# Turning the attention probabilities with VectorE blocks and transfers instead of TensorE transposes

**Profile.** The page is one execution under the profiler, slowest core; times in us unless marked ns, Lnnn a source line. Parts: engine busy times, 40 slices in busy tenths (PEclk is TensorE's granted clock), DMA queues, the critical chain, the costliest instruction groups (busy, mean ns, idle before and its releaser), DMA issues.

```text
span 2697.5 us, 61313 instructions
## 1 busy us (share of the span) xinstructions
PE 2570.3 (95%) x20258; PEld 2137.7 (79%) x20258; DVE 2101.4 (78%) x4083; ACT 1782.9 (66%) x6186; POOL 891.0 (33%) x527
## 2 busy tenths in 40 slices
PE   7899999999999999999999999999999999977665
PEld 6788888888888888888888888888888888865554
DVE  5977878777787787877877778777787787875887
ACT  4666666666666666666666666666666666665988
POOL 2133333223233233322323333323232233122877
PEclk9999999999999999999999999999999999988888
DMA  5545545445454454444545445445454454587997
GB/s 218 191 163 184 179 165 191 165 174 188 163 192 166 180 186 168 180 172 167 196 163 183 169 179 194 164 174 181 165 189 166 181 191 155 195 317 309 413 420 286
DMA packets 154767, 538.26 MB, mean 200 GB/s; under 512 B 17554, under 2 KB 50322, under 8 KB 107666
## 3 DMA queue, kind: packets, MB, share of 16 engines
q1 hardware_dynamic: 154514, 534.87, 53.3%
HBM read 425.75 MB, written 109.05 MB: 198 GB/s over the span
## 4 chain that ended last, share of the span: by engine, by line
PE 88%; DVE 3%; ACT 3%; ACTq 2%; issue 2%; POOL 0%; DMA 0%; SPq 0%; DVEq 0%; POOLq 0%
PE bank L541 79%; PE bank L592 8%; ACT bnT L1523 2%; ACTq L1507 2%; ACTq L1523 1%; PE bank L1419 1%; DVE prob L1049 1%; PE bank L1458 0%; DVE prob L1032 0%; DVE x_in L1588 0%; DVE table_area L1604 0%; ACT prob L873 0%; DMA prob<-wqT 0%; DVE abs_max L1060 0%; DVE neg_max L1055 0%
## 5 line engine op out<-in xcount | busy, mean ns | idle before, releaser
L873 ACT ACTIVATE prob<-prob,neg_max 128x128 f32<-128x128 f32 x2024 | 783.1, 395 | 7.8 <-DVE abs_max L1060 7.8
L497 POOL TENSOR_TENSOR norm<-norm,constants 128x1 f32<-128x1 f32 x125 | 68.5, 548 | 1402.0 <-DVE norm L1104 1402.0
L873 ACT ACTIVATION_READ_ACCUMULATOR prob<-prob,neg_max 128x1 f32 x2024 | 392.7, 194 | 0.0
L487 POOL TENSOR_TENSOR moments<-moments,conv 128x1024 f32 x122 | 296.2, 2428 | 233.7 <-ACT conv L920 208.1
L859 ACT ACTIVATE qk<-bank 128x512 f32<-128x512 f32 x256 | 152.6, 597 | 319.5 <-PE bank L541 319.5
L1032 DVE SCALAR_TENSOR_TENSOR prob<-bank,adj_in 128x512 f32<-128x512 f32 x508 | 314.4, 682 | 10.2 <-PE bank L541 10.2
L1049 DVE TENSOR_TENSOR prob<-prob,inv_sum 128x2048 f32<-128x2048 f32 x126 | 291.0, 2309 | 4.3
L1055 DVE TENSOR_REDUCE neg_max<-prob 128x16 f32<-128x2048 f32 x127 | 289.4, 2279 | 0.0
L1060 DVE TENSOR_REDUCE abs_max<-prob 128x16 f32<-128x2048 f32 x127 | 289.3, 2278 | 0.0
L473 POOL TENSOR_TENSOR xT_lo<-xT_in,xT_hi 128x1024 fp32r<-128x1024 f32 x62 | 274.8, 4432 | 5.0
L866 ACT ACTIVATE probT<-bank 128x512 f32<-128x512 f32 x504 | 260.3, 612 | 12.1 <-PE bank L592 12.1
(11 more groups left out here) (179 smaller groups left out, 5912.4 us busy)
## 6 DMA issues: line engine op xcount, KB each, us to landing
expert_hi<-expert_hi_scratch SPq DMA_DIRECT2D x123, 1024.0 KB, 4.8
expert_lo<-expert_lo_scratch SPq DMA_DIRECT2D x123, 1024.0 KB, 6.9
x_in<-x SPq DMA_DIRECT2D x128, 256.0 KB, 2.6
x_scratch<-x SPq DMA_DIRECT2D x128, 256.0 KB, 2.4
conv_in<-conv_scratch SPq DMA_DIRECT2D x32, 1024.0 KB, 11.9
x_in<-x_scratch SPq DMA_DIRECT2D x32, 1024.0 KB, 10.3
out<-x_in SPq DMA_DIRECT2D x32, 1024.0 KB, 13.6
xT_in<-xT SPq DMA_DIRECT2D x63, 512.0 KB, 3.5
```

The lines of the kernel that those rows point to most:

```text
L487: pool.tensor_tensor(acc, acc, conv[:, :, :].rearrange("p k d -> p (k d)"), ALU.add).then_inc(moments_added, 1)
L873: last = act.activation(prob[:, par2, h, :], prob[:, par2, h, :], ACT.Exp, bias=neg_max2[:, par2, h:h + 1], scale=2.0, accum_out=row_sum[: ...
```

**Starting point.**

| what | value |
|---|---|
| time, median of 3 runs | 2696.92 us (2695.84 to 2697.48) |
| the profiled execution's own time, its span | 2697.48 us, 2697.5 us |
| busy share: TensorE, VectorE, ScalarE, GpSimd | 95%, 78%, 66%, 33% |
| chain that ended last | TensorE 88%; of it line 541 (all matrix products) 79%, line 592 (transposes) 8% |
| transposes, line 592 | x2016, 243.5 us busy, mean 274 ns |
| ScalarE's copies of them, line 866 | x504, 260.3 us busy, mean 612 ns |
| VectorE's normalisation, line 1049 | x126, 291.0 us busy, mean 2309 ns |
| exponentials, line 873 | x2024, mean 395 ns for 128x128 |
| load of one expert's high half | 1024 KB, 4.8 us to landing |
| from 100 to 2300 us | TensorE busy 2199.88 of 2200.00 us, granted clock 1.00, DMA engines 0.49 busy |

**Task.**

```python
def attention(x, adj):                       # layer 0; 16 heads of 32
    q, k, v = heads(x @ Wq.T), heads(x @ Wk.T), heads(x @ Wv.T)
    a = einsum('bhnd,bhmd->bhnm', q, k) * D ** -0.5 + (adj + adj)[:, None]
    a = where(any(a != 0, axis=-1), a, -inf)
    p = softmax(a, axis=-1); p = where(isnan(p), 0, p)
    return merge(einsum('bhnm,bhmd->bhnd', p, v)) @ Wo.T

x = layernorm(x + attention(x, adj))         # x: 128 graphs x 128 nodes x 512, adj: 128 x 128 x 128
# layer 1: one of 4 experts per graph, chosen by the mean of its nodes
out = adj @ (x @ expert_w[top1])
y = relu(batchnorm_per_expert(out))
x = layernorm(x + y)
```

**Change tried.** The TensorE transposes of the probabilities and ScalarE's copies of their banks leave the pipeline for all graphs but the last. VectorE transposes 32x32 blocks instead: a block's columns are every fourth column of the probabilities, and each of the two instructions a graph takes eight heads. Four transfers a graph, each of 32 partitions with four runs of 2 KB, place the blocks in `probT`, and the product with v reads them with a strided access. VectorE normalises the upper eight heads in one instruction; ScalarE multiplies each of the lower eight by its own inverse sum. SyncE's list of instructions is now unrolled, and the scratch for dynamic transfers is set to 1024.

```diff
--- before.py
+++ after.py
@@ -106,6 +106,12 @@
         picker = sb("picker", [P, (2 * E - 1) * (P // E)])
         picked = sb("picked", [P, 2, P])
 
+        QUADS = 4
+        BLK = P // QUADS
+        flip = sb("flip", [P, QUADS, HEADS, BLK])
+        HALF = HEADS // 2
+        by_block = probT[:, :, :].rearrange("p h n -> p (h n)").rearrange("p (i h n) -> p i h n", i=QUADS, h=HEADS)
+
         RING = 10
 
         def over(name, shape, first, dt=F32):
...
@@ -356,6 +366,10 @@
                     load_resident(3)
                 b = t - 1
                 if live(b):
+                    wait(sp, flipped, 2 * b + 2)
+                    wait(sp, pv_done, b)
+                    for q in range(QUADS):
+                        sp.dma_start(by_block[:, q, :, :], flip[BLK * q:BLK * q + BLK, :, :, :]).then_inc(exchanged, 16)
                     wait(sp, residual_added, b)
                     sp.dma_start(x_in[:, :], x[bass.ds(b, 1), :, :].rearrange(
                         "b n d -> n (b d)")).then_inc(ld_x, 16)
...
@@ -437,7 +451,7 @@
                 sp.wait_ge(rows_summed, 2)
                 load_place(9)
 
-            run_slots(sp, slot, -4)
+            run_slots_unrolled(slot, -4)
             tail()
             for par in range(2):
                 sp.wait_ge(st_x1[par], 16 * (B // 2))
...
@@ -579,20 +592,6 @@
                         [(w_hi[k][:, j, c * P:(c + 1) * P], w_lo[k][:, j, c * P:(c + 1) * P]) for j in range(C)],
                         [(xT_hi[:, nxt, j, :], xT_lo[:, nxt, j, :]) for j in range(C)]).then_inc(qk_done, 1)
 
-                def turn(c):
-                    b = t - 1
-                    if not live(b):
-                        return
-                    if c == 0:
-                        wait(pe, normalised, b + 1)
-                        if live(t):
-                            wait(pe, biased, HPC * (t + 1))
-                        wait(pe, probT_copied, C * b)
-                    for h in range(HPC):
-                        last = pe.transpose(ps_heads[c][:, h * P:(h + 1) * P],
-                                            prob[:, pv_mod(u, -1, 2), HPC * c + h, :], ident[:, :])
-                    last.then_inc(turned, 1)
-
                 def times_v(c):
                     b = t - 1
                     if not live(b):
@@ -600,11 +599,11 @@
                     if c == 0:
                         wait(pe, v_copied, b + 1)
                         wait(pe, y_split, b - 1)
-                    wait(pe, probT_copied, C * b + c + 1)
+                        wait(pe, exchanged, 16 * QUADS * (b + 1))
                     for h in range(HPC):
                         col = (HPC * c + h) * HD
                         last = mm(ps_c[HD * h:HD * h + HD, c * P:(c + 1) * P],
-                                  v[:, pv_mod(u, -1, 4), col:col + HD], probT[:, HPC * c + h, :], True, True)
+                                  v[:, pv_mod(u, -1, 4), col:col + HD], by_block[:, :, HPC * c + h, :], True, True)
                     if c == C - 1:
                         last.then_inc(pv_done, 1)
 
@@ -639,11 +638,6 @@
                         [(xT_hi[:, xpar, j, at:at + P], xT_lo[:, xpar, j, at:at + P])
                          for j in range(C)],
                         [(w_hi["v"][:, j, :], w_lo["v"][:, j, :]) for j in range(C)]).then_inc(v_done, 1)
-                turn(0)
-                turn(1)
-                turn(2)
-                turn(3)
-
                 def adj_times_x1():
                     b = t - 3
                     if live(b):
...
@@ -859,13 +852,6 @@
                         act.activation(units((side + 1) % 2, c, k), src[:, :].rearrange("p (g n) -> p g n", g=4),
                                        ACT.Copy).then_inc(qk_copied, 1)
 
-                def copy_turned(c):
-                    if live(t - 1):
-                        wait(act, turned, C * (t - 1) + c + 1)
-                        wait(act, pv_done, t - 1)
-                        act.activation(probT[:, HPC * c:HPC * (c + 1), :].rearrange("p h n -> p (h n)"),
-                                       ps_heads[c][:, :], ACT.Copy).then_inc(probT_copied, 1)
-
                 def exps(b, par2, h0, h1):
                     if live(b):
                         for h in range(h0, h1):
@@ -886,15 +872,23 @@
                 round_oT(t - 2)
                 exps(t - 1, pv_mod(u, -1, 2), HEADS // 2, HEADS)
 
+                def normalise_lower():
+                    b = t - 1
+                    if live(b):
+                        p2 = pv_mod(u, -1, 2)
+                        wait(act, zero_rows_out, b + 1)
+                        for h in range(HALF):
+                            last = act.activation(prob[:, p2, h, :], prob[:, p2, h, :], ACT.Copy,
+                                                  scale=inv_sum[:, h:h + 1])
+                        last.then_inc(lower_normalised, 1)
+
                 copy_projected(0, u, ps_a)
+                normalise_lower()
                 copy_projected(1, u, ps_b)
                 if live(t + 2):
                     wait(act, v_done, t + 3)
                     wait(act, pv_done, t - 1)
                     act.activation(v[:, pv_mod(u, 2, 4), :], ps_a[:, :], ACT.Copy).then_inc(v_copied, 1)
-                for c in range(C):
-                    copy_turned(c)
-
                 b = t - 3
                 if live(b):
                     y2 = pv_mod(u, -3, 2)
...
@@ -1027,7 +1021,7 @@
                 if live(t):
                     wait(dve, scores_done, t + 1)
                     wait(dve, ld_adj[u % 2], 16 * (half(i, u) + 1))
-                    wait(dve, turned, C * (t - 1))
+                    wait(dve, flipped, 2 * (t - 1))
                     for h in range(HPC):
                         dve.scalar_tensor_tensor(
                             out=prob[:, u % 2, h:HEADS:HPC, :],
@@ -1040,15 +1034,27 @@
                 if live(b):
                     p2 = pv_mod(u, -1, 2)
                     wait(dve, exp_done, b + 1)
+                    wait(dve, flipped, 2 * b)
                     dve.reciprocal(inv_sum[:, :], row_sum[:, p2, :]).then_inc(sum_inverted, 1)
                     wait(dve, sum_inverted, b + 1)
                     dve.scalar_tensor_tensor(out=inv_sum[:, :], in0=abs_max[:, p2, :], scalar=0.0,
                                              in1=inv_sum[:, :], op0=ALU.not_equal,
                                              op1=ALU.mult).then_inc(zero_rows_out, 1)
                     wait(dve, zero_rows_out, b + 1)
-                    dve.tensor_tensor(prob[:, p2, :, :], prob[:, p2, :, :],
-                                      inv_sum[:, :].unsqueeze(2).to_broadcast([P, HEADS, P]),
-                                      ALU.mult).then_inc(normalised, 1)
+                    dve.tensor_tensor(prob[:, p2, HALF:HEADS, :], prob[:, p2, HALF:HEADS, :],
+                                      inv_sum[:, HALF:HEADS].unsqueeze(2).to_broadcast([P, HALF, P]),
+                                      ALU.mult).then_inc(upper_normalised, 1)
+
+                    def flip_half(heads):
+                        dve.transpose(flip[:, :, heads, :].rearrange("p j h n -> p h j n"),
+                                      prob[:, p2, heads, :].rearrange("p h (m j) -> p h j m", j=QUADS)
+                                      ).then_inc(flipped, 1)
+
+                    wait(dve, exchanged, 16 * QUADS * b)
+                    wait(dve, upper_normalised, b + 1)
+                    flip_half(slice(HALF, HEADS))
+                    wait(dve, lower_normalised, b + 1)
+                    flip_half(slice(0, HALF))
 
                 if live(t):
                     wait(dve, biased, HPC * (t + 1))
...
@@ -1164,7 +1171,7 @@
             def normalise_last(c):
                 heads = slice(HPC * c, HPC * (c + 1))
                 dve.wait_ge(last_exp_done, c + 1)
-                dve.wait_ge(normalised, L)
+                dve.wait_ge(normalised, 1)
                 dve.reciprocal(inv_sum[:, heads], row_sum[:, L % 2, heads]).then_inc(last_inverted, 1)
                 dve.wait_ge(last_inverted, c + 1)
                 dve.scalar_tensor_tensor(out=inv_sum[:, heads], in0=abs_max[:, L % 2, heads], scalar=0.0,
@@ -1663,7 +1670,7 @@
         "beta": np.asarray(L1_gnn_bn_beta).reshape(E, C, P).transpose(2, 0, 1),
     }
     arrays = {k: np.ascontiguousarray(a) for k, a in arrays.items()}
-    nc = bacc.Bacc("TRN2", target_bir_lowering=False, num_devices=1)
+    nc = bacc.Bacc("TRN2", target_bir_lowering=False, num_devices=1, dynamic_dma_scratch_size=1024)
     ins = [nc.dram_tensor(k, a.shape, F32, kind="ExternalInput").ap() for k, a in arrays.items()]
     out = nc.dram_tensor("out", (B, N, D), F32, kind="ExternalOutput").ap()
     graph_block_program(nc, *ins, out)
```

More of the change, by code:

```diff
@@ L199, in graph_block_program @@
         normalised = sem("normalised")
+        upper_normalised = sem("upper_normalised")
+        lower_normalised = sem("lower_normalised")
```

(19 more changed lines are left out.)

**Predicted.** VectorE's 15.25 + 0.66 - 1.15 + 2.26 = 17.0 us a graph beside TensorE's 16.94, taken as 17.5 with ScalarE's delay: 1.18 us less over 126 graphs, 149 us, gives 2548 us, range 2480 to 2680.

**Effect.** New time over old: 1.0846, so slower.

The changed kernel took 2923.89 us (median of four runs, 2920.56 to 2926.36) against 2696.38 us for the kernel before on the same chip. The ratio is 1.0846 with a 95% interval of 1.083 to 1.0861: 8.5% slower, where 5.5% faster was forecast.

The account below looks back on a forecast made before the run.

Parts of the forecast that it names:

- 17.5 were forecast: Steady loop: the slot the changed kernel was to take, 17.5 us a graph, 1.18 us less than before.
- TensorE's gain and what replaces it: Steady loop: removing sixteen transposes frees TensorE of 1.74 us a graph, 219 us in all; VectorE becomes the second limit.
- VectorE's two waits behind TensorE: VectorE's slot: waits of 1.68 and 1.09 us for TensorE's results, which can shrink to nothing.
- 16.94 us that were forecast for TensorE: Steady loop: TensorE's work left a graph without the transposes, from 18.68 us before.
- the price of a flip: VectorE's two added flips: about 1.13 us each for 1024 elements a partition, estimated from a multiplication's pace; 2.26 us a graph.
- VectorE's other instructions keep their lengths: VectorE's slot: its 15.25 us of work a graph was carried over, changed only by the halved multiplication and the flips.
- no price for the loop: VectorE's slot: the sum of 17.0 us a graph held no term for its loop's return.
- the transfers: Between flips and product with v: 1 MB a graph, 4.8 us, just fitting about 5 us of TensorE's other work.
- ScalarE's half: Second flip: it waits for ScalarE's eight multiplications, 0.3 to 0.4 us each, ending about 0.5 us after the first flip.
- the halved multiplication: VectorE's slot: the 2.29 us multiplication is halved, saving 1.15 us a graph.
- The opposite side named in the forecast: VectorE's flips: scattered reads at half the pace add 2.2 us, 19.7 us a graph, about 2825 us; chance of slower 0.16.

**Why the prediction was wrong.**

The change was forecast at 2548 us, 5.5% faster, and the kernel took 2923.89 us, 8.5% slower than the 2696.38 us before. The main cause: VectorE became the engine that sets the slot, and its list of instructions takes 20.42 us a graph where 17.5 were forecast, against 18.68 us that TensorE set before. The largest part is the two flips (transpositions of 32x32 blocks, eight heads each), 2.01 us each. With their blocks made of adjacent columns instead of every fourth one, and nothing else changed, a flip took 1.24 us and the kernel 2732.85 us, 191 us less. (That kernel pairs the rows of v with the probabilities of other nodes; it prices the read and is no replacement.)

- **Right: TensorE's gain and what replaces it.** The forecast said that TensorE would be rid of 1.74 us a graph, that VectorE would become the second limit, and that VectorE's two waits behind TensorE, 1.68 and 1.09 us a graph, would shrink to nothing. Both went (the first was for ScalarE's copy of a TensorE result), and VectorE's share of the chain that ended last is 38%, TensorE's 6%. With adjacent columns, GpSimd's subtraction held back and VectorE's loop written out, one slot took 16.98 us with TensorE busy for 98.7% of the steady stretch, beside the 16.94 us that were forecast for TensorE.
- **Wrong, the step that failed: the price of a flip.** It was taken from the pace of a multiplication, 1.13 us for 1024 elements a partition, and the forecast itself says that no row has such a transposition. It measured 2.01 us. The flips hold VectorE 3.83 us a graph instead of 2.26: 1.57 us of the 2.92 that are missing. With adjacent columns the same transposition took 1.24 us, so 0.77 of the 0.88 us that a flip was underpriced come with the read of every fourth column. A copy with that scattered read took 1.10 us; what it takes with adjacent columns was not run, so whether the read costs a copy something too stays open.
- **Wrong: that VectorE's other instructions keep their lengths.** The small product on the inverse sums went from 0.24 to 1.04 us, 0.80 us a graph. Where GpSimd's subtraction, which occurs in every second graph on average, is under way, the product lasts until it ends: in one slot it ended at 1307.97 us, GpSimd's instruction at 1307.94. Before the change the order was the other way round: GpSimd's subtraction took 4.54 us, with VectorE's 2.29 us multiplication inside it, and 2.40 us after. With that subtraction held until the flips were done, the product took 0.175 us and the kernel 2806.58 us, 117 us less. The Trainium skill, page "SBUF — State Buffer", section Terms, says that VectorE and GpSimd share a pair of ports under a lock that lasts a whole instruction, and that the loser blocks. The trace agrees: whoever came second waited to the other's end.
- **Wrong: no price for the loop.** Each return of VectorE's loop over eight slots cost 3.6 us, 43.1 us over 98 graphs, 0.44 us a graph; in the kernel before the view of the waits has no such stop. With the loop written out the stops were gone and the kernel took 2847.72 us, 76 us less; 0.44 x 126 = 55 us of these are the stops, the rest shorter waits for scores and smaller gaps. The Trainium skill, page "Runtime: NRT & Kernel Launch", section Instruction fetch mechanics, says that a taken branch to code outside the current window waits for a fetch. The stop, and its end with the loop written out, agree with it; that the stop is such a fetch is not shown, and why VectorE's loop in the kernel before returned without one, no run tells.
- **Off, but of little weight: the transfers.** They were to fit into about 5 us of TensorE's other work. In one slot the flips ended at 1313.27 us and the product with v began at 1320.59, 7.3 us later, and on average TensorE waited 1.23 us a graph. With the transfers left out, and v multiplied with the blocks as they lie, the kernel still took 2878.64 us, so they cost 45 us, net of a small product that grew by 0.17 us in that run. They act through VectorE, which waits 24.9 / 98 = 0.25 us a graph for the late scores; with the transfers left out it waited for none.
- **ScalarE's half was on time.** VectorE waited for it 5.0 us over 98 graphs, 0.05 us each, where 0.5 were allowed for.

The terms make up the slot: 17.5 forecast, + 1.57 flips, + 0.80 small product, + 0.44 loop, + 0.25 late scores, - 0.45 for ScalarE's half make 20.1 of the 20.42 us measured. The remaining 0.3 us were not taken apart, save that the halved multiplication took 1.23 us where 1.14 were counted. SyncE's written-out list and the new size of the scratch for transfers were in every run, so no run prices them. The opposite side named in the forecast, a flip with scattered reads at half the pace, 2825 us, had the right mechanism, within the chance of 0.16 for slower. As a number it was right in part by errors that cancel: it charged 2.2 us for the flips where 1.57 were measured, kept 0.45 us too much for ScalarE's half, and had no price for the small product and the loop, 1.24 us together. With adjacent columns, the later subtraction and the loop written out together the kernel took 2546.6 us. That this lies next to the forecast of 2548 us is chance: it is another kernel, without VectorE's loop and with the blocks cut otherwise.

**What to carry to other kernels.**

When work moves from a full engine to one that is 78% busy, the new engine's list has to be priced in full, and an instruction that no row shows in that form is a range and not a number. Here a flip took 1.24 or 2.01 us by its read alone, and with the flips as measured the forecast's own sum is 17.5 + 1.57 = 19.07 us a graph against 18.68 before, slower and not faster. That price was enough to turn the sign; with flips of 1.24 us and nothing else changed the kernel was still 1.3% slower, as the other costs were left. A shift of an engine's work by a microsecond can also make it lose a race it had won, so look which instructions of VectorE and GpSimd start beside each other. To find out whether a wait sets the pace, take its cause away: TensorE's 1.23 us a graph for transfers looked like 155 us and were 45.

**What the runs showed of the hardware that was not expected.**

- A 32x32 transposition on VectorE of 128x1024 fp32 took 1.24 us with adjacent columns and 2.01 us with every fourth column (a step of 16 bytes); a copy with that step took 1.10 us. The Trainium skill, page "SBUF — State Buffer", section Specifications (TRN2), gives lines of 16 bytes and a penalty for each cross to a new one; by that each element of this read would pay. The slower flip agrees. For the copy it is open: a cast of 2048 adjacent elements took 1.22 us, 0.61 us for 1024 as an estimate, but the copy itself was not run with adjacent columns.
- VectorE's product of two SBUF tensors on 16 elements a partition took 0.18 us alone and up to 2.34 us beside a 2.40 us instruction of GpSimd. Where the subtraction was held back it ran beside one of VectorE's reductions, and neither became longer: 2.24 us for that reduction and 2.41 us for the subtraction.
- The return of a loop cost VectorE 3.6 us on average and up to 3.9 us in the changed kernel; in the kernel before no such stop shows.
- Four transfers from SBUF to SBUF took SyncE 4.09 us to issue in one slot, about 1 us each; over the steady stretch one took 0.65 us in the median and up to 2.5. Loads of x took 0.34 us.
- With TensorE idle for a tenth of the steady stretch, its granted clock there fell from 1.00 to 0.93. In one slot, behind a wait of 1.61 us, the granted clock was 0.50 from 1301.30 to 1304.30 us, the lower of its two levels (1.2 of 2.4 GHz), and the scores group took 2.09 us against 1.17 us before; a slot later, behind a wait of 1.33 us, the clock was 1.00 and the scores took 1.17 us again.
